# Six-layer windowed attention: new beat numbers that set the order of instructions on every engine

### Which function is being tuned?

```python
for i in range(6):
    x = attn_layer(shift_tokens(x), Wqkv[i], q_scale[i], k_scale[i], Wo[i]) + x
    x = ffn_layer(shift_tokens(x), ln_g[i], ln_b[i], W1[i], b1[i], W2[i], b2[i]) + x

def attn_layer(x, Wqkv, qs, ksc, Wo):          # x: [2, 256, 128]
    q, k, v = heads(x @ Wqkv)                    # 16 heads of 64
    q, k = l2norm(q) * qs, l2norm(k) * ksc
    q = q * cos * scale + rotate_half(q) * sin * scale
    k = k * cos / scale + rotate_half(k) * sin / scale
    return local_attention(q, k, v) @ Wo         # softmax over this window of 32 and the one before

def ffn_layer(x, g, bln, W1, b1, W2, b2):
    a, gate = split(layernorm(x) * g + bln) @ W1 + b1)
    return a * gelu(gate) @ W2 + b2
```

### What was edited?

The table of beats has new numbers, and nothing else differs: the instructions, their operands, waits and buffers are the same, and only their order in each engine's queue is another. In a few places the order of two steps of the same work turns round between engines (the sum of squares now stands before the square in beats, and the rotation's sum before the sine product, each on another engine than its partner). `y1`, the residual sum on VectorE, came at once after the shifted sum (beat -8.38); now it comes at beat 6.5 of the feed-forward, and `ln_norm`, behind it in the same body, goes with it.

```diff
--- before.py
+++ after.py
@@ -621,11 +621,11 @@
 
 
 WINDOW_BEATS = {
-    "period": 53.78, "lag": 19.52, "part": 2.52, "qk": 4.37, "square": 0.62, "ss": 1.92, "rnorm": 2.86, "hat": 3.02, "cos": 4.66,
-    "sin": 6.3, "rot": 7.03, "turn": 7.11, "turned": 8.46, "values": 2.25, "next_values": 2.85, "v_copy": 1.8, "unit0": 11.95,
-    "unit1": 16.52, "unit2": 21.23, "unit3": 25.83, "max": 1.95, "exp": 2.99, "sum": 3.64, "norm": 5.61, "p_turn": 5.98, "p_copy": 7.57,
-    "av": 8.53, "o_copy": 10.4, "out0": 32.51, "out1": 37.73, "ffn": 39.82, "centre": 0.48, "y1": -8.38, "ln_square": 2.91, "var": 2.84,
-    "rstd": 6.12, "ln_norm": 6.77, "up": 7.48, "gelu": 10.11, "gated": 9.46, "down": 9.61, "y2": 13.93, "table": 2.33, "move": -26.19,
+    "period": 54.28, "lag": 19.22, "part": 2.51, "qk": 4.24, "square": 1.32, "ss": 1.13, "rnorm": 3.31, "hat": 2.81, "cos": 4.52,
+    "sin": 7.4, "rot": 6.06, "turn": 7.07, "turned": 9.04, "values": 2.94, "next_values": 2.14, "v_copy": 2.16, "unit0": 12.06,
+    "unit1": 16.26, "unit2": 21.13, "unit3": 26.21, "max": 1.14, "exp": 3.98, "sum": 3.52, "norm": 6.45, "p_turn": 6.57, "p_copy": 8.11,
+    "av": 9.03, "o_copy": 10.61, "out0": 33.5, "out1": 38.64, "ffn": 39.9, "centre": 1.06, "y1": 6.5, "ln_square": 2.68, "var": 3.57,
+    "rstd": 5.96, "ln_norm": 3.88, "up": 9.26, "gelu": 10.52, "gated": 9.39, "down": 9.67, "y2": 13.46, "table": -1.23, "move": -5.56,
 }
 
 
```

### Where does the old version spend its time?

The page is one execution under the profiler, slowest core; times in us unless marked ns, Lnnn a source line. Parts: engine busy times, 40 slices in busy tenths (PEclk is TensorE's granted clock), DMA queues, the critical chain, the costliest instruction groups (busy, mean ns, idle before and its releaser), DMA issues. The chain is left out here.

```text
span 851.9 us, 19736 instructions; the slowest of 8 cores (845.1 to 851.9 us)
## 1 busy us (share of the span) xinstructions
PE 724.4 (85%) x7765; PEld 505.3 (59%) x7765; DVE 630.3 (74%) x1264; ACT 519.0 (61%) x1174; POOL 403.0 (47%) x431
## 2 busy tenths in 40 slices
PE   6878999899899989898988997698958777688873
PEld 4754676577557656665775576466747564244561
DVE  3559977996888799689959982355998539799455
ACT  3326876777677777767767864456835446266632
POOL 1507755673666467456736750506992255400000
PEclk9799999999999999999999998898987687599997
DMA  8311101050106013210501010303002010100000
GB/s 236 116 33 45 41 8 28 18 158 20 45 2 176 1 45 88 91 44 2 175 3 44 8 41 1 99 2 81 2 0 50 1 52 20 31 1 2 1 1 12
DMA packets 18604, 38.85 MB, mean 46 GB/s; under 512 B 6216, under 2 KB 12360, under 8 KB 16464
## 3 DMA queue, kind: packets, MB, share of 16 engines
q1 hardware_dynamic: 18512, 37.59, 15.7%
HBM read 24.21 MB, written 0.26 MB: 29 GB/s over the span
## 5 line engine op out<-in xcount | busy, mean ns | idle before, releaser
L1015 POOL TENSOR_TENSOR wb_work<-wb_work,wb_tab 128x256 f32<-128x256 f32 x192 | 158.6, 850 | 53.6 <-DVE wb_work L941 53.1
L762 PE MATMUL bank<-wb_w_qkv,wb_ysh 128*128 128x512 f32 x192 | 103.3, 621 | 5.2 <-DVE wb_ysh L1085 3.6
L1020 POOL TENSOR_TENSOR wb_work<-wb_work 128x512 f32<-128x512 f32 x48 | 63.3, 1320 | 73.3 <-DVE wb_work L949 72.4
L861 ACT ACTIVATE wb_work<-bank 128x512 f32<-128x512 f32 x96 | 56.9, 593 | 55.3 <-PE bank L762 54.7
L949 DVE TENSOR_TENSOR wb_work<-wb_work,wb_tab 128x512 f32<-128x512 f32 x96 | 81.5, 849 | 0.2
L1026 POOL TENSOR_TENSOR wb_pr<-wb_pr,wb_den 128x512 f32<-128x512 f32 x48 | 50.0, 1042 | 52.3 <-DVE wb_den L971 52.3
L768 PEld LDWEIGHTS bank<-ident,wb_work 128*128 128x128 f32 x384 | 44.6, 140 | 50.4 <-DVE wb_work L954 26.5
L935 DVE TENSOR_REDUCE wb_ss<-wb_work 128x8 f32<-128x512 f32 x96 | 65.2, 679 | 12.2 <-ACT wb_work L861 12.2
L941 DVE SCALAR_TENSOR_TENSOR wb_work<-wb_rn,bank 128x512 f32<-128x512 f32 x96 | 65.1, 678 | 10.4 <-ACT wb_rn L867 8.4
L768 PE MATMUL bank<-ident,wb_work 128*128 128x128 f32 x384 | 59.8, 278 | 9.2 <-DVE wb_work L954 9.2
L898 ACT ACTIVATE wb_pt<-bank 64x512 f32<-64x512 f32 x96 | 56.3, 587 | 6.3 <-PE bank L804 5.8
(11 more groups left out here) (477 smaller groups left out, 1799.5 us busy)
## 6 DMA issues: line engine op xcount, KB each, us to landing
wb_w_qkv<-in_L_ffn_Wqkv SPq DMA_DIRECT2D x6, 1536.0 KB, 8.5
wb_vs<-wb_v SPq DMA_DIRECT2D x12, 768.0 KB, 5.2
wb_w_o<-in_wb_wo SPq DMA_DIRECT2D x6, 512.0 KB, 9.4
wb_w<-in_L_ffn_W SPq DMA_DIRECT2D x6, 341.0 KB, 9.6
wb_vs<-wb_v SPq DMA_DIRECT2D x12, 128.0 KB, 5.8
wb_w<-in_wb_w SPq DMA_DIRECT2D x6, 192.0 KB, 9.7
sk_operands<-sk_PQ SPq DMA_DIRECT2D x2, 512.0 KB, 5.4
wb_scales<-in_wb_scales SPq DMA_DIRECT2D x6, 128.0 KB, 6.7
```

Of the source, the lines that this page charges most:

```text
L762: e.matmul(self.B[n % 2][:, :], self.ysh[:, 128 * t:128 * t + 128], w.w_qkv[:, l % 2, f:f + 512], start=True, stop=True).then_inc(self.qk. ...
L861: e.activation(self.sq[:, n % 2, :], self.B[n % 2][:, :], ACT.Square).then_inc(self.squared.sem, 1)
L1015: a = e.tensor_tensor(rb[:, :, o:o + 32], hat[:, :, s:s + 32], tab[:, l % 2, 2 * j + 1, t:t + 1, o:o + 32].to_broadcast([128, 8, 32]), ALU ...
L1020: e.tensor_tensor(ra, ra, rb, ALU.add).then_inc(self.rotated[0].sem, 1)
```

### How fast was the old version?

| | |
|---|---|
| time, median of 3 (lowest to highest) | 854.35 us (853.9 to 854.97) |
| profiled execution, its own time | 853.69 us |
| span of its slowest core (core 5; all cores 845.1 to 851.9) | 851.9 us |
| mean granted TensorE clock of that core, of full speed | 0.925 |
| busy in the whole span: PE, DVE, ACT, POOL | 724.4, 630.3, 519.0, 403.0 us |
| first and last q/k projection of the six layers (L762) | 59.9 and 497.1 us |
| last output projection of the six layers (L829) | 521.7 us |

### What was predicted before the run?

TensorE was taken as the bound, VectorE close behind: 4 us off for shape changes, 3 us off for blocking, 3 us back for new waits, net 4 us off, 850 us; 838 to 864 us in 8 of 10 cases.

### Faster or slower?

The kernel now needs 1.5% less time.

The changed kernel takes 842.21 us (median of 4, 838.51 to 843.57) against 854.55 us: the ratio is 0.9849, 95% interval 0.9814 to 0.9884, so 1.5% faster, some 12 us. The change was forecast as 850 us, faster by 4 us. TensorE's, VectorE's and ScalarE's queues have a new order; GpSimd's and SyncE's came out of the new numbers exactly as they were.

A forecast was written before the change was run, and what follows sets the result against it.

The forecast's parts named there:

- 4 us off for changes of the array's shape: On TensorE, placing a score group beside a value group saves perhaps a fifth of about 19 us: 4 us.
- 3 us off for blocking: At TensorE's queue head, transposes L768 (9.2 us) and L847 (11.9 us) waited for VectorE, 21 us; 3 us saved.
- 3 us back for new waits: Waits that the new order brings, such as the late residual sum and the normalisation tied behind it, cost 3 us.
- That TensorE bounds the stage and only waits can be saved: TensorE bounds, VectorE close behind; no work removed, so gains come from PE idle, some 30 us, and shape-change gaps.
- the 19 us that I put on all of them: At most 192 shape changes on TensorE over all layers and streams, about 0.1 us each, together about 19 us.
- That the waits of weight loads (26.5 us at the transposes) overlap matmuls and are mostly free: Weight-load waits behind the same VectorE results, 26.5 us at L768, overlap matmuls and are mostly free.
- The late residual sum and normalisation on VectorE: The late residual sum and the normalisation tied behind it bring new waits, named within the 3 us back.
- The strongest way to the slow side: With VectorE at 85%, late inputs lose 1 us more in each of 12 layer passes: 862 us; slower 0.38.

### Why the prediction came out right in direction and range, and which of its steps did not

**The outcome and its main cause.** The kernel is 1.5% faster, 842.21 against 854.55 us, because the three queues of TensorE, VectorE and ScalarE fit together better. In each pass of the six-layer stage (from one layer's start to the next one's, both streams) TensorE is held 2.1 us less by results that are not ready when they come to the head of its queue: a pass without a fall of the clock and without a pause takes 74.4 instead of 76.5 us, and of it TensorE is held 5.4 instead of 7.5 us (held: the time between two starts on TensorE beyond the shortest that the same pair of instructions takes). And its granted clock no longer falls to half in this stage. Five passes make 10.5 us; the clock had fallen in 19 of 40 passes (five on each of eight cores), 2.4 of five, at about 1.4 us each, which makes 3.3 us. The sum, 13.8 us, meets the 13.7 us by which the stage became shorter in the median of the cores. The whole kernel became 12.3 us shorter; where the 1.4 us between the two went was not followed.

**That it is a joint property of the queues is shown by the kernels between the two.** With TensorE's queue alone in the new order the kernel took 873.44 us (ratio 1.0192), with all but TensorE's 864.52 us (1.0083), with only the feed-forward's beats new 860.81 us (1.0057), with only those old 864.48 us (1.0094). Every mixture is slower than both wholes. With only the old feed-forward's beats in the new table, TensorE's queue is exactly that of the changed kernel, and the gain is gone all the same. One turn in ScalarE's queue (the second stream's GELUs behind, instead of ahead of, one exponential and one pair of norm steps), made in five layers of the new kernel, took the whole gain away (857.18 us, 1.0025), as TensorE then stood 3.00 us at the first down product of each pass; with the GELUs moved ahead in the old kernel alone it took 0.6% more than before (859.11 us), and together with the matching turn on VectorE (three gated products ahead of a sum of exponentials) it brought nothing either (859.46 us, 1.0033), the wait only moving from the down products to the mask. So that turn is needed within the new order and is not the source of the gain by itself. Which smallest set of turns carries it stays open.

**What of it was luck.** The forecast was 4 us off, worked out as 4 us off for changes of the array's shape, 3 us off for blocking and 3 us back for new waits. Its whole net gain was the shape term, and that term measured 0.3 us; without it the sum says that nothing changes. So the direction came out right by luck, and the range held the result because it was wide (838 to 864 us) and not because the steps did. The gain of 12 us was three times the forecast one and came from the two terms that were set against each other to nothing, and from the clock, which was in no term.

**Step by step.**

- That TensorE bounds the stage and only waits can be saved: right. TensorE's idle and hidden waits are what changed; its work is the same.
- 4 us off for fewer or cheaper changes of the array's shape: wrong. TensorE changes its shape 192 times in the old order and 192 times in the new one, since a group of scores (64x32 tiles) and a group of value products (128x64) never come to stand side by side in either: a mask with whole tiles stands right ahead of each group of scores. Only the neighbours changed: a projection behind a change costs 0.10 us more, four transposes behind one 0.06 us more, a group ahead of value products 0.09 us more, and with these prices all changes cost some 10.6 us before and 10.3 us after. The term is 0.3 us, and the 19 us that I put on all of them was nearly double. The kernel before shows the price:

```profile
241.66 1.10 PE L796 MATMUL bank<-wb_kt,wb_qt 64*32 64x64 f32 x64
242.69 1.12 PE L781 MATMUL bank<-wb_w_qkv,wb_ysh 128*128 128x512 f32 x2
243.65 0.60 PE L768 MATMUL bank<-ident,wb_work 128*128 128x128 f32 x4
...
244.52 1.02 PE L762 MATMUL bank<-wb_w_qkv,wb_ysh 128*128 128x512 f32 x2
245.38 1.02 PE L781 MATMUL bank<-wb_w_qkv,wb_ysh 128*128 128x512 f32 x2
```

  Behind the scores the projection holds the engine from 242.69 to 243.65, 0.96 us; behind transposes from 244.52 to 245.38, 0.86 us. The Trainium skill, TensorEngine Tiling (Array Packing), Key Properties, says that a change of the tiling mode drains TensorE; the trace agrees, at 0.1 us.
- 3 us off for waits at the head of TensorE's queue, and 3 us back through new waits: the mechanism was right and both sizes were off. In a pass without such disturbances TensorE was held 1.80 us less at the down products, 0.75 less at the transposes of q and k, 0.41 less at those of the probabilities and 0.41 less at the variance product; it was held 0.90 us more at the q and k projections and 0.45 us more at the mask. Over five passes that is some 17 us off where 3 were put, and 7 us back where 3 were put. The net of all waits is about 10 us, not nothing.
- That the waits of weight loads (26.5 us at the transposes) overlap matmuls and are mostly free: right for the larger part. With 26.5 us of them listed, and 9.2 us of waits of matmuls, TensorE was held some 12 us at these transposes over the stage. At the down products the list of weight loads, 16.5 us, is nearer to the 15 us held than the 11.9 us of the matmuls. PE's idle time tells only half of the gain: summed over a pass it fell by 1.1 us (4.8 to 3.7) where the pass fell by 2.1. The rest lay at nearly the same places: nine listed waits with 4.6 us of idle time held TensorE 5.7 us before, and four with 3.5 us held it 3.7 us after, as each wait begins behind the modelled end of a matmul.
- The late residual sum and normalisation on VectorE, feared to bring waits: TensorE's stretch that holds the first stream's feed-forward took 22.98 us before and 22.96 us after. No cost is to be seen; they were not tried alone.
- The clock was not in the sum at all. In the kernel before it fell behind the two waits at the second stream's down products in 19 of 40 passes, and some 3 of the 12 us came from there.
- The strongest way to the slow side, an order that meets late inputs and loses 1 us in each of the streams' passes, did not come true here; the mixtures of the two orders show that it is real, with 3.3 us lost in an undisturbed pass when TensorE's new queue is put into the old kernel (79.8 against 76.5 us), and 3.5 us when its old queue is put into the new one (77.9 against 74.4 us).

### What carries over to other kernels?

When several in-order queues feed each other, judge a new order as a whole: single turns, or one engine's order taken alone, can be slower although the whole is faster. Read the length of one steady pass and TensorE's stretches between fixed instructions, not its idle time, since each wait costs more than the idle time that is shown for it. Count the shape changes in both orders before crediting an order with fewer of them, and look whether a wait sits where the clock falls behind it, as such a wait costs twice. When a forecast comes out right, ask which of its terms made it so.

### What did the runs show of the hardware that was not expected?

- The clock falls on short waits. Behind two waits of 0.54 and 1.12 us, with matmuls around them, the granted clock fell to half (1.2 GHz) in 19 of 40 passes; around one of 3.00 us in 32 of 40; behind one of 2.76 us in 34 of 40; behind one of 1.78 us in 2 of 40; behind one of 1.40 us, in the changed kernel, in none. A fall stretched 64 scores from 1.10 to 1.93 us and a projection from 1.12 to 1.85 us, and a pass by about 1.4 us. The Trainium skill, TensorE: Matmul & The Clock Gate, What's actually happening, gives these two levels, 1.2 and 2.4 GHz; the trace agrees in the five passes of the kernels before and after, where no other level is granted.
- Elsewhere the profiles hold a third granted level, 0.81 of full, on cores 0 to 3 alone: in the changed kernel ahead of the first pass on cores 0 and 1 (for 14 us), and, in the old kernel with the second stream's GELUs and gated products moved ahead, in 14 of 20 passes on these four cores.
- A ScalarE table load takes 1.28 us, and the next activation starts 0.01 to 0.02 us behind it. The Trainium skill, ScalarE: Activation LUTs, What ACT_TABLE_LOAD costs, gives about 1283 ns for the load, which the trace meets, and about 1380 ns for a drain on top, which no load in these rows shows; the measurement decides.
- In all ten kernels TensorE sometimes pauses in the middle of a group although nothing is awaited (0.88 us inside the 64 scores, until 349.74 us, in the kernel before), up to three times on a core in four passes and up to 2.2 us in all. With such pauses core 5 had passes of 77.7 and 77.8 us without a fall of the clock. Of the 58 pauses of 0.15 us or more, 56 end 2.2 to 2.9 us after the start of a packet of 16384 bytes on DMA queue 8, which the page lists as instructions (62 packets, 1.02 MB) and which come some 9 us apart. That points to TensorE waiting for its instructions; no run tried it.
